# Gathers of a graph layer spaced by a small GpSimd clear, in smaller parts, and a counting loop whose first product writes the banks

### Which function is being tuned?

```python
# second layer: x_hyp = expmap0(h); rows, cols = src, dst; vals = edge_weight
gamma = 2.0 / clip(1.0 - sum(x_hyp * x_hyp), EPS)
gx = gamma * x_hyp
num = segment_sum(vals[:, None] * gx[cols], rows)
den = segment_sum(vals * (gamma[:, 0] - 1.0)[cols], rows)
...                                  # num / den, halved as a Moebius product, logmap0
x = x + _L1_gnn_ref(h, src, dst, edge_weight)
# third and fourth layers: sums over the same edges, which the kernel takes as
# products with a matrix of how many edges join each pair of nodes
dst = minimum((3125 * uniform(50000) ** 2.0).astype(int32), 99999)   # then sorted
```

### What does the change do?

A clear of 128x4 floats follows each gather on GpSimd, which waits for it before the next gather; the wait for landed gathers is gone. The buffers become 13 parts of 8 rows, each with its semaphore; a part is gathered again when its rows have been added. VectorE takes the additions of a block three blocks later. ScalarE computes `gap` of a visit before `stat` of the visit before it. TensorE's first visit of a block overwrites the banks, in place of the clearing products, and the closing product of each block is gone; every block therefore gets at least two visits.

```diff
@@ -194,8 +194,8 @@
                 step(dve.tensor_tensor(hit[:, 0:ET], meets[:, 0:ET], iota_t[:, 0:ET], ALU.mult))
                 step(dve.tensor_reduce(last[:, k:k + 1], hit[:, 0:ET], AX.X, ALU.max))
             step(dve.tensor_scalar(first[:, :], first[:, :], -1.0, 511.0, ALU.mult, ALU.add))
-            step(dve.tensor_scalar(span[:, :, 0], first[:, :], float(ET - 1), None, ALU.min))
-            step(dve.tensor_tensor(last[:, :], last[:, :], span[:, :, 0], ALU.max))
+            step(dve.tensor_scalar(span[:, :, 0], first[:, :], float(ET - 2), None, ALU.min))
+            step(dve.scalar_tensor_tensor(last[:, :], span[:, :, 0], 1.0, last[:, :], ALU.add, ALU.max))
             step(dve.tensor_scalar(span[:, :, 1], last[:, :], 1.0, None, ALU.add))
             step(dve.tensor_copy(span_i[:, :, :], span[:, :, :].rearrange("p k t -> p t k")))
             dve.sem_inc(out_ready, 1)
@@ -1267,10 +1267,9 @@
 
 
 
-    BUFS, ROWS = 4, 26
-    SETS = SLOT_ROWS // ROWS
+    PART, PARTS_KEPT, LAG = 8, 13, 3
+    KEPT = PART * PARTS_KEPT
     RING, BANKS = 8, 2
-    BATCH = 8
     HALF = GROUP // 2
     BANK = 512
     stat, mov = c.sb("stat", [P, RING, P], BF16), c.sb("mov", [P, RING, IL], BF16)
@@ -1281,13 +1280,14 @@
     here, ends = c.sb("here", [PARTS3, SLOT_ROWS], BF16), c.sb("ends", [PARTS3, SLOT_ROWS])
     slot, when_i = c.sb("slot", [P, SLOT_ROWS], I32), c.sb("when_i", [P, SLOT_ROWS], I32)
     when, chunk_row = c.sb("when", [P, SLOT_ROWS]), c.sb("chunk_row", [1, SLOT_ROWS], I32)
-    got = c.sb("got", [P, BUFS, ROWS, D + 1])
+    got = c.sb("got", [P, KEPT, D + 1])
+    pause, paused = c.sb("pause", [P, 4]), c.sem("paused")
     count = [c.ps(f"count{k}", (P, 2 * BANK)) for k in range(BANKS)]
     p_slot, p_weight, p_reach, p_chunk = c.ps("p_slot"), c.ps("p_weight"), c.ps("p_reach"), c.ps("p_chunk")
     loaded, v, turned, sought, ready, counting = (c.sem(n) for n in ("loaded", "v", "turned", "sought", "ready", "counting"))
-    gathered, free = c.lanes("gathered"), [c.sem(f"free{k}") for k in range(BUFS)]
+    gathered = [c.gather_sem(f"gathered{k}") for k in range(PARTS_KEPT)]
     mov_ready, gap_ready, stat_ready, slot_free = c.sem("mov_ready"), c.sem("gap_ready"), c.sem("stat_ready"), c.sem("slot_free")
-    sum_ready, sum_free = c.sem("sum_ready"), c.sem("sum_free")
+    sum_free = c.sem("sum_free")
     saved, added = [c.sem("saved0"), c.sem("saved1")], c.sem("added")
     ct_v = ct_dram.rearrange("(b p l) -> p b l", p=P, l=IL)
     ranges = K["range"]
@@ -1309,16 +1309,15 @@
         def _(pool):
             pool.iota(when_i[:, :], [[1, SLOT_ROWS]], base=0, channel_multiplier=0).then_inc(counting, 1)
             pool.wait_ge(ready, 1)
-            for n in range(SETS):
-                buf = n % BUFS
-                if n >= BUFS:
-                    pool.wait_ge(free[buf], n // BUFS)
-                for r in range(ROWS):
-                    t = n * ROWS + r
-                    if t % IN_FLIGHT == 0 and t:
-                        wait_landed(pool, gathered, t)
-                    pool.indirect_dma_start(got[:, buf, r, :], None, rec_dram,
-                                            bass.IndirectOffsetOnAxis(ap=slot[:, t:t + 1], axis=0)).then_inc(gathered[t % IN_FLIGHT], 16)
+            for t in range(SLOT_ROWS):
+                part = t // PART
+                if t % PART == 0 and part >= PARTS_KEPT:
+
+                    pool.wait_ge(added, (part - PARTS_KEPT + 1) * PART)
+                pool.indirect_dma_start(got[:, t % KEPT, :], None, rec_dram,
+                                        bass.IndirectOffsetOnAxis(ap=slot[:, t:t + 1], axis=0)).then_inc(gathered[part % PARTS_KEPT], 16)
+                pool.memset(pause[:, :], 0.0).then_inc(paused, 1)
+                pool.wait_ge(paused, t + 1)
 
         @block.vector
         def _(dve):
@@ -1343,24 +1342,22 @@
 
             made = counter(dve, "made")
             tiles = range_registers(dve)
-            regs = [dve.alloc_register(f"row_chunk{k}") for k in range(BATCH)]
+            regs = [dve.alloc_register(f"row_chunk{k}") for k in range(PART)]
 
             def add_row(t):
 
-                n, r = t // ROWS, t % ROWS
-                buf = n % BUFS
-                if r == 0:
-                    wait_landed(dve, gathered, (n + 1) * ROWS)
-                if t % BATCH == 0:
-                    dve.reg_load(regs, chunk_row[0:1, t:t + BATCH])
-                at_chunk = dve.snap(regs[t % BATCH], min_val=0, max_val=NB - 1)
+                part = t // PART
+                if t % PART == 0:
+                    dve.wait_ge(gathered[part % PARTS_KEPT], 16 * PART * (part // PARTS_KEPT + 1))
+                    dve.reg_load(regs, chunk_row[0:1, t:t + PART])
+                at_chunk = dve.snap(regs[t % PART], min_val=0, max_val=NB - 1)
                 out = sums[:, t % 2, bass.ds(at_chunk, 1), :].rearrange("p a f -> p (a f)")
                 if t >= 2:
                     dve.wait_ge(added, t - 1)
-                dve.scalar_tensor_tensor(out, got[:, buf, r, :], weight[:, t:t + 1], out, ALU.mult, ALU.add).then_inc(added, 1)
-                if r == ROWS - 1:
-                    dve.wait_ge(added, t + 1)
-                    dve.sem_inc(free[buf], 1)
+                dve.scalar_tensor_tensor(out, got[:, t % KEPT, :], weight[:, t:t + 1], out, ALU.mult, ALU.add).then_inc(added, 1)
+
+            def rows_by(b):
+                return max(0, b - LAG) * SLOT_ROWS // BLOCKS
 
             for b in range(BLOCKS):
                 if b % GROUP == 0:
@@ -1371,13 +1368,18 @@
                     dve.wait_ge(slot_free, n + 1)
                     dve.tensor_scalar(at_slot(mov, at), K["iota_low"][:, :], K["low"][:, bass.ds(t, 1)], None, ALU.is_equal).then_inc(mov_ready, 1)
                     dve.reg_add(made, made, 1)
-                for t in range(b * SLOT_ROWS // BLOCKS, (b + 1) * SLOT_ROWS // BLOCKS):
+                for t in range(rows_by(b), rows_by(b + 1)):
                     add_row(t)
+            for t in range(rows_by(BLOCKS), SLOT_ROWS):
+                add_row(t)
+            dve.wait_ge(added, SLOT_ROWS)
 
         @block.scalar
         def _(act):
             act.preload_act_table(ACT.Relu)
+            act.copy(at_slot(gap, RING - 1), K["zero"][:, 0:P]).then_inc(gap_ready, 1)
             matched = counter(act, "matched")
+            visits = [counter(act, f"visits{k}") for k in range(2)]
             tiles = range_registers(act)
 
             def take(b):
@@ -1386,9 +1388,16 @@
                 before = b // HALF // 2
                 if k == 0 and before >= 1:
                     act.wait_ge(saved[half], 16 * before)
-                act.wait_ge(sum_ready, b + 1)
+
+                act.wait_ge(slot_free, act.snap(visits[b % 2], min_val=1, max_val=BLOCKS * ET) + RING)
                 pair = count[b % BANKS][:, :].rearrange("p (a l) -> p a l", l=BANK)[:, :, 0:IL // 2]
                 act.copy(cst[:, half, k, :].rearrange("p (a l) -> p a l", a=2), pair).then_inc(sum_free, 1)
+
+            def narrow_of_the_last(n):
+
+                before = act.snap((n + RING - 1) % RING, min_val=0, max_val=RING - 1)
+                act.wait_ge(gap_ready, n + 1)
+                act.activation(at_slot(stat, before), at_slot(gap, before), ACT.Relu, bias=1.0, scale=-1.0).then_inc(stat_ready, 1)
 
             for b in range(BLOCKS):
                 if b % GROUP == 0:
@@ -1396,13 +1405,15 @@
                 ids = K["iota_ten"][:, b % GROUP * P:(b % GROUP + 1) * P]
                 with act.Fori(*tiles_of(act, tiles, b)) as t:
                     n, at = slot_of(act, matched)
-                    act.wait_ge(slot_free, n + 1)
+
+                    act.wait_ge(mov_ready, n + 1)
                     act.activation(at_slot(gap, at), ids, ACT.Abs, bias=K["offset"][:, b // GROUP, bass.ds(t, 1)]).then_inc(gap_ready, 1)
-                    act.wait_ge(gap_ready, n + 1)
-                    act.activation(at_slot(stat, at), at_slot(gap, at), ACT.Relu, bias=1.0, scale=-1.0).then_inc(stat_ready, 1)
+                    narrow_of_the_last(n)
                     act.reg_add(matched, matched, 1)
+                act.reg_mov(visits[b % 2], matched)
                 if b >= 1:
                     take(b - 1)
+            narrow_of_the_last(act.snap(matched, min_val=1, max_val=BLOCKS * ET))
             take(BLOCKS - 1)
 
         @block.tensor
@@ -1417,24 +1428,26 @@
             used = counter(pe, "used")
             tiles = range_registers(pe)
             pe.sem_inc(slot_free, RING)
+
+            def visit(banks, first):
+
+                n, at = slot_of(pe, used)
+                pe.wait_ge(stat_ready, n + 2)
+                moving = at_slot(mov, at)
+                pe.matmul(banks[0], at_slot(stat, at), moving[:, 0:IL // 2], start=first, stop=True, skip_group_check=True)
+                pe.matmul(banks[1], at_slot(stat, at), moving[:, IL // 2:IL], start=first, stop=True, skip_group_check=True).then_inc(slot_free, 1)
```

(18 more changed lines are left out.)

### Where does the old version spend its time?

One profiled execution on the slowest core, in us unless ns is written; L12 is line 12 of the kernel. 1 busy time (PEld: TensorE's weight loads), 2 busy tenths in 40 slices (PEclk: granted clock), 3 DMA queues, 4 the chain that ended last, 5 costly groups with the idle time before them and its releaser, 6 DMA issues. The chain is left out here.

```text
span 4657.2 us, 47765 instructions
## 1 busy us (share of the span) xinstructions
PE 1697.7 (36%) x10711; PEld 958.0 (21%) x10711; DVE 2833.9 (61%) x4928; ACT 1748.2 (38%) x4626; POOL 1878.2 (40%) x1844
## 2 busy tenths in 40 slices
PE   3162111100000000006666332322222179899989
PEld 2142111100000000001221110111111168444444
DVE  5837599873777779884554333657777757422131
ACT  1334311102565658335665433234444355010011
POOL 0044555556777720024555553277767340000000
PEclk6576555555555555555655666655555589999999
DMA  3000000016666620001222222277778445767845
GB/s 131 14 19 1 3 1 1 1 58 181 175 185 178 183 55 0 0 14 37 63 63 72 63 64 60 97 227 243 241 230 256 114 131 146 293 241 268 281 157 204
DMA packets 215391, 553.46 MB, mean 119 GB/s; under 512 B 46178, under 2 KB 112412, under 8 KB 214405
## 3 DMA queue, kind: packets, MB, share of 16 engines
q0 software_dynamic: 99984, 272.83, 20.7%
q1 hardware_dynamic: 115188, 278.18, 17.3%
HBM read 485.70 MB, written 65.20 MB: 118 GB/s over the span
## 5 line engine op out<-in xcount | busy, mean ns | idle before, releaser
L2829 PE MATMUL fourth_bank<-fourth_tile,fourth_z 128*128 128x512 f16 (+1 forms) x2800 | 559.6, 361 | 19.7 <-DVEq L2990 10.1
L1320 POOL DMA_INDIRECT blend_got<-rec,blend_slot x416 | 401.7, 966 | 365.7 <-DMA blend_got<-rec,blend_slot 252.0
L2191 POOL DMA_INDIRECT heads_got<-rec,heads_slot x416 | 467.6, 1124 | 185.4 <-issue 123.6
L1724 POOL DMA_INDIRECT sum_got<-rec,sum_slot x416 | 451.9, 1086 | 164.9 <-issue 127.5
L1044 POOL DMA_INDIRECT table<-edges_record,edges_place x391 | 393.0, 1005 | 292.3 <-DMA table<-edges_record,edges_place 186.2
L258 PE MATMUL blend_count<-blend_mov,blend_stat 128*128 x980 | 366.7, 473 | 326.8 <-DVE blend_mov L1372 180.0
L214 PE MATMUL edges_p_key<-kept_ident,edges_key_row 128*128 128x128 f32 x4 | 1.1, 428 | 1024.8 <-DVEq L176 1024.8
L1798 DVE TENSOR_TENSOR first_y<-first_y,sum_got 128x516 f32 x416 | 290.8, 699 | 126.5 <-issue 33.5
L1372 DVE TENSOR_SCALAR blend_mov<-built_iota_low,built_low 128x800 f16 x490 | 217.0, 444 | 210.6 <-issue 103.9
L2829 PEld LDWEIGHTS fourth_bank<-fourth_tile,fourth_z 128*128 128x128 f16 x2800 | 261.6, 99 | 311.4 <-issue 14.7
L2304 DVE TENSOR_TENSOR third_a_y<-third_a_y,heads_got 128x520 f32 x416 | 287.8, 692 | 55.9 <-issue 41.5
(11 more groups left out here) (675 smaller groups left out, 4471.1 us busy)
## 6 DMA issues: line engine op xcount, KB each, us to landing
fourth_tile<-cs SPq DMA_DIRECT2D x100, 800.0 KB, 4.5
fourth_tile<-ct SPq DMA_DIRECT2D x100, 800.0 KB, 4.3
ct<-blend_cst SPq DMA_DIRECT2D x20, 1000.0 KB
heads_counts<-ct SPq DMA_DIRECT2D x25, 800.0 KB
cs<-heads_flipped SPq DMA_DIRECT2D x25, 800.0 KB
attend_cnt<-ct SPq DMA_DIRECT2D x50, 256.0 KB
sort_low_wide<-low SPq DMA_DIRECT2D x4, 3136.0 KB
attend_cnt<-ct SPq DMA_DIRECT2D x25, 288.0 KB
```

The lines of the kernel that those rows point to most:

```text
L1320: pool.indirect_dma_start(got[:, buf, r, :], None, rec_dram, bass.IndirectOffsetOnAxis(ap=slot[:, t:t + 1], axis=0)).then_inc(gathered[t % ...
L1724: pool.indirect_dma_start(got[:, t % (HELD * PART), :], None, rec_dram, bass.IndirectOffsetOnAxis(ap=slot[:, t:t + 1], axis=0)).then_inc(g ...
L2191: pool.indirect_dma_start(got[:, buf, r, :], None, rec_dram, bass.IndirectOffsetOnAxis(ap=slot[:, t:t + 1], axis=0)).then_inc(gathered[buf ...
L2829: last = pe.matmul(bank[m][:, 0:w], z2[s % 2][:, k, part, :], tile[:, n % RING, at:at + w], start=(k == 0 and part == 0), stop=(k == NB - ...
```

### How long did it take before?

| | before |
|---|---|
| time, median of three runs | 4563.77 us |
| span of the profiled execution | 4657.2 us |
| TensorE busy | 1697.7 us (36%) |
| VectorE busy | 2833.9 us (61%) |
| ScalarE busy | 1748.2 us (38%) |
| GpSimd busy | 1878.2 us (40%) |
| the 416 gathers of this stage (L1320), busy | 401.7 us |
| idle time of GpSimd just before them | 365.7 us |

### Faster or slower?

The kernel now needs 4.1% less time.

The changed kernel takes 4377.32 us, median of four runs (4376.79 to 4382.11), against 4563.19 us for the kernel before; the ratio is 0.9592, 95% interval 0.9581 to 0.9604.

The account below looks back on a forecast made before the run. GpSimd's gathers were taken as the bound: 416 at about 1.55 us are 645 us, with a tail of some 8, so the stage falls from 779 to about 655 us, by 124; predicted kernel 4443 us, range 4400 to 4500.

Parts of the forecast that it names:

- the gathers as what sets the pace: Second layer's stage, GpSimd: 416 gathers at 1.82 us, 757 us in all, set the stage's 779 us.
- the landing wait as what the change removes: GpSimd before every fourth gather: some 2.36 us each, 252 us in all, is taken away.
- the queue to take the faster pace: Second layer's gathers: queue takes 1.55 us, as first-layer gathers without landing waits took 1.48 us each.
- TensorE's 300 clearing and closing products: TensorE: the 200 clearing and 100 closing products are off the path.
- the size of what replaces the landing wait: GpSimd after each gather: a clear with the wait for it, estimated at 0.25 to 0.35 us.
- The forecast pitch: GpSimd, per gather: 0.95 gather, 0.30 issue, 0.3 clear and wait, about 1.55 us; 416 take 645 us.
- the stage of before: Unchanged kernel, first gather to end of last copy: 779 us.
- The forecast gain of the stage: Second layer's stage: falls from 779 to about 655 us, by 124.
- a longer list of semaphores to reset: Semaphore reset: the longer list gives back 2 us of the gain.
- the forecast of 4443: Whole kernel: 4443 us, range 4400 to 4500; chance of faster by over 0.2% 0.92.
- The tail: End of the stage: shrinks from 22 to some 8 us, only the last part of 8 rows being left.
- The next limit: ScalarE: 490 visits near 1.05 us, 515 us, plus about 110 for 100 copies: 625 us, close under the gathers.

### Why the kernel became faster, and by more than was forecast

**The main cause is the pace of GpSimd.** The stage of the second layer lasts as long as its 416 gathers, one behind the other. The kernel before stopped every fourth gather until all had landed, and needed 1.836 us a gather; the changed one needs 1.420 us. Over 416 gathers that is 173 of the 186 us. With the gathers' part of the change alone the kernel took 4386.5 us; with the old landing waits put back into the otherwise changed kernel it took 4552.6 us, against 4563.2 before and 4377.3 after.

**What the prediction had right.** It named the gathers as what sets the pace, took the landing wait as what the change removes, expected the queue to take the faster pace, and held TensorE's 300 clearing and closing products to be off the path; with them still in place, and the gathers' part alone changed, all but 9 us of the gain was there. The parts other than the gathers' pacing bring 9 to 13 us, as much as the shorter tail (from the last gather's start to the end 11.8 us in place of 22.7).

**The step that failed: the size of what replaces the landing wait.** The forecast pitch was 1.55 us, the sum of 0.95 for the gather, 0.30 of issue, and 0.3 for the clear and the wait for it. The issue time and the time of the clear do not add up, for they overlap. The changed kernel's GpSimd timeline shows the steady state:

```profile
2331.57 0.95 POOL L1317 DMA_INDIRECT blend_got<-rec,blend_slot  x1 [0.27 <-POOL blend_pause L1319]
2332.52 0.12 POOL L1319 MEMSET blend_pause<- 128x4 f32 x1
2332.91 0.95 POOL L1317 DMA_INDIRECT blend_got<-rec,blend_slot  x1 [0.27 <-POOL blend_pause L1319]
...
2336.53 0.28 POOL L1319 MEMSET blend_pause<- 128x4 f32 x1
2337.08 0.95 POOL L1317 DMA_INDIRECT blend_got<-rec,blend_slot  x1 [0.27 <-POOL blend_pause L1319]
```

and with the clears taken out:

```profile
2333.91 0.94 POOL L1316 DMA_INDIRECT blend_got<-rec,blend_slot  x1 [0.30 <-issue]
2335.16 0.94 POOL L1316 DMA_INDIRECT blend_got<-rec,blend_slot  x1 [0.30 <-issue]
```

Between the end of a gather and the start of the next lie 0.12 us of clear and 0.27 of wait and issue, 0.39 us, where without a clear 0.30 lie. So a clear with its wait costs 0.09 us at best, a pitch of 1.34. Some clears and gathers last longer (one clear above takes 0.28 us; the means are 152 ns against a least of 115, and 980 against 949), which makes it 1.42: 0.98 of gather, 0.15 of clear and 0.29 of wait and issue. That is 0.13 us a gather under the forecast, 54 us over 416. A second clear and wait measured 0.22 us a gather in the mean and 0.16 at best (starts 1.50 us apart in place of 1.34), more than the first, as it would if the first had used up the issue time. With a clear that nothing waited for, the kernel took 4321.7 us, with none 4317.3 us.

A smaller error went the same way: the stage of before was taken as 779 us from a profile that was 93 us longer than the timed runs; in one that was not, it is 785. The forecast gain of the stage was 779 - 655 = 124 us, the measured one 785 - 601 = 184. Two small terms: 2 us were set down for a longer list of semaphores to reset, which no run shows; the gap behind the stage became 2.1 us shorter (4.9 in place of 7.0). And 4563.8 less 124 is 4440 us; the forecast of 4443 has 3 us more that the sum does not explain.

**The tail** behind the 416 gathers was forecast at 8 us and is 10 (601 less 416 times 1.420). It is not the eight rows themselves. The changed kernel's timeline at its end:

```profile
2670.14 0.36 SPq L1457 DMA_DIRECT2D ct<-blend_cst  x1
...
2681.02 0.12 POOL L1319 MEMSET blend_pause<- 128x4 f32 x1
2689.73 2.20 DVE L1357 SCALAR_TENSOR_TENSOR second_sums<-blend_got,blend_weight,second_sums 128x129 f32 x8 [12.81 <-DMA blend_got<-rec,blend_slot]
```

The last additions start 9.7 us after the start of the last gather, while the gathers whose landing the trace gives landed a median of 2.6 and at most 5.0 us after theirs. The last 1000 KB store of counts was issued at 2670.14, shortly before. Other runs fit a delay by that store in part: from the end of the last gather to the last additions it was 8.7 us here, with the store 11 us before that end, and 4.8 us in the kernel with a landing wait on one semaphore, with the store 20 us before it; but that is still more than the 2.4 to 2.5 us of most parts for which VectorE waits in mid-stage. No run took the store away, so the cause is open.

**The next limit** was put too high: ScalarE's counting was forecast at 625 us. With the old counting loop and gathers free of waits, where that loop did end last, the stage took 580 us (2087.5 to 2667.4). At 601 us this limit did not touch the result. It would have at a faster pace: without clears the changed kernel takes 4317.3 us, and the kernel before with the same free gathers 4357.7. So the smaller parts, the later additions and the rewritten loop together are worth 40 us there (16 of them because gathers no longer wait for a free buffer of 26 rows) and 9 to 13 in the change as it was made; no run has the rewritten loop alone.

**What was removed, in full.** Four steps lead from the kernel before to the changed one; each is taken by the ratios of the runs to the kernel before that was timed beside them. Everything but the pacing of the gathers gives 13 us (4552.6 us, with the old stop on four semaphores kept). Waiting for the same landings on one semaphore in place of four, on GpSimd and on VectorE, gives 49 (4499.5 us). Not waiting for landings at all gives 183 (4317.3 us). The clears then cost 59 (4377.3 us); the sum is 186. Nearly all of the 49 us is the price of wait instructions and not of landings: with the one semaphore kept and, on GpSimd, three waits beside it for things long done, the kernel took 4547.9 us, and 47 of them were back.

Of the landing itself, the Trainium skill, page "DMA: Bandwidth & Descriptors", section on the anatomy of one DMA, says that a DMA issued by GpSimd has a fixed cost of about 2.0 us, mostly the confirmation of the last write. The figures here are near that: 1.86 to 1.94 us from the end of the fourth gather to the start of the next when one semaphore is waited for, and a median of 2.6 us from the start of a gather, 0.95 us long, to its landing. No run separates the confirmation from the rest.

### What carries over to other kernels?

Where one engine issues a long row of DMAs, look at its pitch first: a wait for landing belongs before the use of the data and the reuse of the buffer, not between the issues. When an instruction is put into a gap that the profile calls "issue", don't add its time to the gap: here 0.12 us of clear and its wait cost 0.09 us at best, and about 0.01 us, less than the runs spread, when nothing waits for the clear. The fastest version found keeps the changed kernel and drops the clears: 4317.25 us, 60 us under the change and 246 under the kernel before. It needs the rest of the change too, which pays that much only once the gathers are that fast. But one of its nine runs took 5284 us, and why is not known; none of the four runs of the changed kernel did so, which is too few to call it safe from this.

### What did the hardware show that was not expected?

- A semaphore wait of GpSimd that is already satisfied still costs 0.16 us: 297 of them, three before most fourth gathers, took the kernel from 4499.5 to 4547.9 us. In the profile it hides in the idle time booked to the DMA. The Trainium skill, page "Perfetto Trace Analysis", section "Identifying Dependency Chains", says that further wait conditions of one instruction may stand as instructions of their own before it; that fits, but no run here looked at those instructions.
- A small clear behind a gather is free unless something waits for it: 4321.7 us with 416 of them, 4317.3 us with none, 4377.3 us with each awaited. The Trainium skill, page "GPSIMD Engine Reference", section "Instruction dispatch", says that completion of an instruction holds back only what waits on its semaphore and not the next GpSimd instruction; the trace agrees, as gathers with an unawaited clear between them start 1.26 us apart in the median, and without any 1.25.
- Clears and gathers of GpSimd last longer beside some work of VectorE. In the changed kernel 300 of the 416 clears took 0.12 us and the other 116 took 0.22 to 0.34, and every one of the 116 overlapped a `mov` instruction of VectorE in the trace; of the 209 clears beside no `mov`, 95 of them beside a row addition, none was longer. With clears that nothing waits for it is 153 of 153, and none of 196. It holds less strictly for the gathers: 107 of the 117 that took over 0.97 us, where the shortest took 0.95, overlapped a `mov`. This is read from traces; no run moved the `mov` instructions away.
